# Warm-up products ahead of the first logits, an earlier gating on GpSimd, and shorter statistics for the last two tiles

## The edit

TensorE runs five calls of `keep_warm` (ten products) before the first logits. GpSimd gates the second half of the first step before it adds the bias to the first half of x_tok, not after. For each of the last two tiles GpSimd computes variance + eps and its power -1/2, two operations instead of four, and VectorE normalises both tiles with (o - mean) * rstd; ScalarE normalised the third one before. In the order lists only the beginning of TensorE's differs, the rest being wrapped anew.

```diff
-        norm_tile = [sb(f"norm_tile{k}", [P, 4]) for k in range(2)]
+        norm_tile = [sb(f"norm_tile{k}", [P, 2]) for k in range(2)]
...
             def small2_tile(k):
-                n, m = norm_tile[k - 2], moments[k - 2]
-                signal = s_small_tile[k - 2]
+                n = norm_tile[k - 2]
                 pool.wait_ge(s_stats_tile[k - 2], 2)
-                gp.tensor_scalar(n[:, 1:2], m[:, 1:2], 1.0, EPS, ALU.mult, ALU.add).then_inc(signal, 1)
-                gp.tensor_scalar(n[:, 0:1], m[:, 0:1], -1.0, 0.0, ALU.mult, ALU.add).then_inc(signal, 1)
-                pool.wait_ge(signal, 2)
-                gp.tensor_tensor(n[:, 2:3], n[:, 1:2], minus_half[:, 0:1], ALU.pow).then_inc(signal, 1)
-                pool.wait_ge(signal, 3)
-                gp.tensor_tensor(n[:, 3:4], n[:, 0:1], n[:, 2:3], ALU.mult).then_inc(s_ln_tile[k - 2], 1)
+                gp.tensor_scalar(n[:, 0:1], moments[k - 2][:, 1:2], 1.0, EPS, ALU.mult, ALU.add).then_inc(s_small_tile[k - 2], 1)
+                pool.wait_ge(s_small_tile[k - 2], 1)
+                gp.tensor_tensor(n[:, 1:2], n[:, 0:1], minus_half[:, 0:1], ALU.pow).then_inc(s_ln_tile[k - 2], 1)
...
-            bias_rows(); bias_first(0); gated(0, 1); bias_first(1); add_bias(1); small1(0, 0); gated(1, 0)
+            bias_rows(); gated(0, 1); bias_first(0); bias_first(1); add_bias(1); small1(0, 0); gated(1, 0)
...
-                if n < 2:
-                    act.wait_ge(s_ln[1], upto(s, 1))
-                    scale, bias_col = m[:, 2, n:n + 1], m[:, 3, n:n + 1]
-                else:
-                    act.wait_ge(s_ln_tile[n - 2], 1)
-                    scale, bias_col = norm_tile[n - 2][:, 2:3], norm_tile[n - 2][:, 3:4]
-                sc.activation(o[:, n, :], o[:, n, :], ACT.Identity, scale=scale, bias=bias_col).then_inc(s_last_norm2[n], 1)
+                act.wait_ge(s_ln[1], upto(s, 1))
+                sc.activation(o[:, n, :], o[:, n, :], ACT.Identity, scale=m[:, 2, n:n + 1], bias=m[:, 3, n:n + 1]).then_inc(s_last_norm2[n], 1)
...
-            norm2(7, 1); norm2(7, 2)
+            norm2(7, 1)
...
             def norm2(s, k):
                 dve.wait_ge(s_ln_tile[k - 2], 1)
-                n, o = norm_tile[k - 2], o_tok[s % ROW_BUFS][:, k, :]
-                v.tensor_scalar(o, o, n[:, 2:3], n[:, 3:4], ALU.mult, ALU.add).then_inc(s_last_norm2[k], 1)
+                o = o_tok[s % ROW_BUFS][:, k, :]
+                v.tensor_scalar(o, o, moments[k - 2][:, 0:1], norm_tile[k - 2][:, 1:2], ALU.subtract, ALU.mult).then_inc(s_last_norm2[k], 1)
...
-            stats2_tile(2); gate_v_tile(3); res2_tile(3); stats2_tile(3); norm2(7, 3)
+            stats2_tile(2); gate_v_tile(3); res2_tile(3); stats2_tile(3); norm2(7, 2); norm2(7, 3)
...
-            logits(0, 0); logits(0, 1); keep_warm(); keep_warm(); attn(0, 0); logits(1); wg_rows(); attn(0, 1)
+            keep_warm(); keep_warm(); keep_warm(); keep_warm(); keep_warm(); logits(0, 0); logits(0, 1)
+            keep_warm(); keep_warm(); attn(0, 0); logits(1); wg_rows(); attn(0, 1); keep_warm(); keep_warm()
```

More of the change, by code:

```diff
@@ L857, in _ @@
-            k_prod(7, 1); v_prod(7, 0); r_prod(7, 1); v_tile(2); v_tile(3)
+            keep_warm(); keep_warm(); keep_warm(); keep_warm(); keep_warm(); logits(0, 0); logits(0, 1)
+            keep_warm(); keep_warm(); attn(0, 0); logits(1); wg_rows(); attn(0, 1); keep_warm(); keep_warm()
+            transpose_y(0, 0); keep_warm(); keep_warm(); keep_warm(); spread(2); attn(1, 0); transpose_y(0, 1)
+            keep_warm(); k_prod(0, 0); attn(1, 1); spread(3); r_prod(0, 0); v_prod(0, 0); attn(2, 0)
@@ new lines, in _ @@
+            k_prod(0, 1); transpose_y(1, 0); r_prod(0, 1); attn(2, 1); transpose_y(1, 1); spread(4)
+            v_prod(0, 1); attn(3, 0); r_prod(1, 0); k_start(1); k_prod(1, 0); k_prod(1, 1); attn(3, 1)
+            transpose_y(2, 0); r_prod(1, 1); spread(5); v_prod(1, 0); transpose_y(2, 1); attn(4, 0)
+            v_prod(1, 1); r_prod(2, 0); k_start(2); transpose_y(3, 0); k_prod(2, 0); k_prod(2, 1); r_prod(2, 1)
+            attn(4, 1); transpose_y(3, 1); spread(6); v_prod(2, 0); attn(5, 0); r_prod(3, 0); k_start(3)
@@ new lines, in _ @@
+            transpose_y(4, 0); r_prod(3, 1); k_prod(3, 0); k_prod(3, 1); spread(7); transpose_y(4, 1)
+            v_prod(2, 1); attn(5, 1); r_prod(4, 0); v_prod(3, 0); k_start(4); attn(6, 0); k_prod(4, 0)
+            r_prod(4, 1); k_prod(4, 1); transpose_y(5, 0); v_prod(3, 1); transpose_y(5, 1); attn(6, 1)
+            v_prod(4, 0); attn(7, 0); r_prod(5, 0); r_prod(5, 1); k_start(5); transpose_y(6, 0)
+            transpose_y(6, 1); k_prod(5, 0); k_prod(5, 1); attn(7, 1); v_prod(4, 1); r_prod(6, 0); k_start(6)
@@ L860 @@
+            transpose_y(7, 0); v_prod(5, 0); k_prod(6, 0); k_prod(6, 1); r_prod(6, 1); v_prod(5, 1)
+            transpose_y(7, 1); k_prod(7, 0); v_prod(6, 0); r_prod(7, 0); v_prod(6, 1); k_prod(7, 1)
+            v_prod(7, 0); r_prod(7, 1); v_tile(2); v_tile(3)
 def kernel(L0_attn_x, L0_attn_Wg, L0_attn_bg, L0_attn_Wout, L0_attn_bout, L0_ffn_W_r, L0_ffn_W_k, L0_ffn_W_v,
```

## What the kernel has to compute

```python
g = sigmoid(x @ Wg + bg)                       # one gate per token
h[t] = (1 - g[t]) * h[t-1] + g[t] * x[t]       # scan along the sequence
y = layernorm(x + h @ Wout.T + bout)
xr = mu_r * y + (1 - mu_r) * y_prev            # y_prev: y of the token before
xk = mu_k * y + (1 - mu_k) * y_prev
out = layernorm(y + sigmoid(xr @ W_r.T) * (relu(xk @ W_k.T) ** 2 @ W_v.T))
```

## The kernel as it stood

| What | Value |
|---|---|
| Time, median of 3 runs | 138.23 us |
| Profiled execution: time | 137.84 us |
| Profiled execution: span in the trace | 135.9 us |
| TensorE busy | 122.8 us, 90% |
| VectorE busy | 106.5 us, 78% |
| ScalarE busy | 103.8 us, 76% |
| GpSimd busy | 94.7 us, 70% |
| Chain of waits that ended last: TensorE's share | 79% |

### Its profile

How to read it: one execution, slowest core, us unless ns; L and a number is a source line. 1 busy time by engine, 2 the same in 40 slices (tenths; PEclk the granted TensorE clock), 3 DMA queues, 4 the chain that set the end, 5 groups by cost and what they waited for, 6 DMA issues and landing times.

```text
span 135.9 us, 2324 instructions
## 1 busy us (share of the span) xinstructions
PE 122.8 (90%) x678; PEld 108.0 (79%) x678; DVE 106.5 (78%) x203; ACT 103.8 (76%) x208; POOL 94.7 (70%) x140
## 2 busy tenths in 40 slices
PE   0689969999999999999999999999999999999900
PEld 0377859889998899889988988899888888989800
DVE  0084999999988997989999689949748977685761
ACT  3040676986987997979897796998879979959770
POOL 2059799779899998965799498851686338356662
PEclk9999999999999999999999999999999999999996
DMA  3799999994951080008044804000400030404444
GB/s 99 193 377 357 360 276 357 335 292 179 204 194 69 0 154 5 0 0 154 5 77 81 153 2 154 0 5 6 148 0 0 25 134 0 154 0 154 150 147 171
DMA packets 13324, 17.58 MB, mean 129 GB/s; under 512 B 768, under 2 KB 10624, under 8 KB 13312
## 3 DMA queue, kind: packets, MB, share of 16 engines
q1 hardware_dynamic: 12016, 13.63, 29.3%
q0 software_dynamic: 1008, 3.67, 14.2%
q10 hardware_dynamic: 288, 0.13, 0.7%
HBM read 9.57 MB, written 4.19 MB: 101 GB/s over the span
## 4 chain that ended last, share of the span: by engine, by line
PE 79%; DMA 5%; DVE 5%; POOL 5%; issue 2%; SPq 1%; POOLq 0%; DVEq 0%
PE y_bank L813 20%; PE v_bank L824 19%; PE attn_bank L748 15%; PE k_bank L777 8%; DMA x_tok<-x 5%; PE k_bank L800 4%; PE y_bank L766 4%; PE k_bank L787 3%; PE k_bank L795 2%; PE gate_bank L730 2%; DVE hidden L569 2%; PE y_bank L763 1%; POOL gx L279 1%; POOL gx L285 1%; POOL norm_tile L335 1%
## 5 line engine op out<-in xcount | busy, mean ns | idle before, releaser
L813 PE MATMUL y_bank<-wr,mixed_r 128*128 128x256 f32 x128 | 30.1, 379 | 0.0
L824 PE MATMUL v_bank<-wv,k_act 128*128 128x256 f32 x120 | 28.4, 379 | 0.0
L813 PEld LDWEIGHTS y_bank<-wr,mixed_r 128*128 128x128 f32 x128 | 23.6, 190 | 3.1
L319 POOL TENSOR_TENSOR o_tok<-o_tok,y_tok 128x512 f32<-128x512 f32 x14 | 18.5, 1321 | 9.7 <-DVE o_tok L631 9.5
L824 PEld LDWEIGHTS v_bank<-wv,k_act 128*128 128x128 f32 x120 | 22.0, 190 | 2.5
L285 POOL TENSOR_TENSOR gx<-x_chan,gate_wide 128x512 f32<-128x512 f32 x14 | 18.6, 1362 | 1.7 <-ACT gate_wide L384 1.7
L435 ACT ACTIVATE shifted<-y_bank,one_minus_mu 128x512 f32<-128x512 f32 x24 | 15.1, 685 | 4.1 <-PE y_bank L766 4.1
L292 POOL TENSOR_TENSOR hidden_lo<-hidden,hidden_hi 128x512 fp32r<-128x512 f32 x12 | 15.8, 1331 | 3.4 <-ACT hidden_hi L400 3.4
L304 POOL TENSOR_TENSOR norm<-norm,minus_half 128x4 f32<-128x4 f32 (+1 forms) x18 | 16.8, 936 | 1.5
L569 DVE TENSOR_TENSOR_SCAN hidden<-gate_bank,hidden,gx 128x512 f32<-128x512 f32 x12 | 15.2, 1275 | 0.7 <-issue 0.5
L478 ACT ACTIVATE o_tok<-o_tok,norm 128x256 f32<-128x256 f32 x28 | 15.3, 609 | 0.0
(11 more groups left out here) (98 smaller groups left out, 275.0 us busy)
## 6 DMA issues: line engine op xcount, KB each, us to landing
x_tok<-x SPq DMA_DIRECT2D x8, 512.0 KB, 8.9
x_chan<-xT SPq DMA_DIRECT2D x7, 512.0 KB, 9.5
x_tok<-bias_tiles POOLq DMA_DIRECT2D x7, 512.0 KB, 4.8
out<-o_tok SPq DMA_DIRECT2D x7, 512.0 KB, 3.0
x_chan<-xT SPq DMA_DIRECT2D x2, 256.0 KB, 4.7
wout<-WoutT SPq DMA_DIRECT2D x1, 256.0 KB, 6.2
wk<-WkT SPq DMA_DIRECT2D x1, 256.0 KB, 8.4
wr<-WrT SPq DMA_DIRECT2D x1, 256.0 KB, 8.7
```

The source lines that it names most:

```text
L319: gp.tensor_tensor(pair(o_tok[s % ROW_BUFS], p), pair(o_tok[s % ROW_BUFS], p), pair(y_tok[s % ROW_BUFS], p), ALU.add).then_inc(s_res2, 1)
L813: last = t.matmul(y_bank[p][:, (k % 2) * C:(k % 2 + 1) * C], mixed_r[s % 2][:, h, k * P:(k + 1) * P], wr[:, h, :], start=(h == 0), stop=(h ...
L824: last = t.matmul(v_bank[:, (k % 2) * C:(k % 2 + 1) * C], k_act[s % 2][:, h, k * P:(k + 1) * P], wv[:, h, :], start=(h == 0), stop=(h == H ...
```

## Forecast, written ahead of the run

Between its first and last stages the kernel was taken as bound by TensorE, so only gains at the ends count: 138.23 - 0.8 (end) - 0.1 (start) = 137.3 us, range 136.5 to 138.3.

## Timing with the edit

Change in run time: -0.38%.

| | Before | After |
|---|---|---|
| Time, median | 138.35 us (21 runs, 137.89 to 139.09) | 137.80 us (21 runs, 137.42 to 138.78) |
| Ratio after / before, 95% interval | | 0.9962 (0.9945 to 0.9980) |
| Profiled execution: time, span | 137.84 us, 135.9 us | 137.95 us, 135.8 us |
| Time less span, mean over the runs | 1.91 us (34 runs, taken later) | 2.18 us (21 runs) |

The kernel became 0.4% faster: 0.53 us by the ratio, 0.55 us by the medians.

A forecast was written before the change was run, and what follows sets the result against it.

The forecast's parts named there:

- The likeliest class: Whole kernel: faster by over 0.5%, given a chance of 0.63.
- the one that had 0.27: Whole kernel: time within 0.5% of before, given a chance of 0.27.
- The tail's 0.8 us: Last tile: with two GpSimd operations instead of four, its normalisation starts at 132.50 instead of 133.30, 0.8 us earlier.
- The final store follows it directly: Kernel's end: the final store directly follows the last normalisation, so its 0.8 us counts in full.
- The start's 0.1 us: First step: warm-up products and earlier gating gain only 0.1 us, 0.4 us less the logits' delay.
- TensorE's order holds the stage: First step: the first attention product, at 10.62, can start only 0.4 us sooner, as its scan ended at 10.24.
- The way to the other side: Start: TensorE still slow after warm-ups, first attention product about 1.1 us late, time 138.5 us; slower by over 0.5%: 0.10.

The follow-up runs named there:

- the start alone: The kernel before with only ten warm-up products and GpSimd's gating ahead of its bias: median 137.79 us, ratio 0.9951.
- the tail alone: The kernel before with only two GpSimd operations for each of the last two tiles and VectorE normalising both: median 137.88 us, ratio 0.9975.

## Review

### Why the prediction was right in its range, and where its sum failed

**The main cause.** The start and the tail each gained, and together they gained hardly more than either alone, because the end of the program gave much of it back. The warm-up products and GpSimd's earlier gating alone took the median from 138.37 to 137.79 us, 0.58 us. The shorter tail alone took it to 137.88, 0.49 us, with an interval that includes no change. Both together took 0.55 us and not 1.07. In the traces the shorter tail brought the last normalisation 0.76 us forward in every profile that has it (4.04 to 4.05 us after the last gating began, instead of 4.80). Against that stand 0.30 us at the exit and 0.27 us outside the span, which come with the tail, and 0.44 us in the landing of the last store, which came with neither part alone (1.77 and 1.74 us from issue to landing there, 2.16 together). The sum, -0.58 - 0.76 + 0.30 + 0.27 + 0.44 = -0.33 us, does not close on the measured -0.53 us (0.9962, interval 0.9945 to 0.9980); its terms come from single traces and from medians whose intervals are some 0.3 us wide each way.

**Part of the hit was luck.** The prediction summed 0.8 us at the end and 0.1 us at the start to 137.3 us; 137.80 us lies in its range of 136.5 to 138.3. Two errors of opposite sign met there: the start gave some 0.5 us more than was counted, and some 1.0 us of give-back at the end was not counted at all. The likeliest class, faster by over 0.5%, did not come; the measured 0.4% lies in the one that had 0.27.

**The tail's 0.8 us: the mechanism and size were right.** The prediction put GpSimd's first operation at 131.60 and the last normalisation at 132.50; they began at 131.48 and 132.41.

**"The final store follows it directly": this step failed.** The store was issued 0.88 us earlier, but the end of the span came 0.14 us earlier and the time outside it grew.
- The landing: a sixth 16 KB transfer of instructions ran from 130.24 to 131.20, just as the stores began. Of the last store's sixteen shares, fifteen were done by 134.33 and one at 134.66. With the warm-up columns in three products instead of ten this transfer was gone and the landing took 1.73 us, not 2.16. The ten products alone do not bring the transfer: with four memsets added to GpSimd's list it was gone too. That the late share and the transfer ran on the same DMA engine is inferred; the trace does not name the engine. The Trainium skill ("Runtime: NRT & Kernel Launch", section "Instruction fetch mechanics") says that code is refilled in 16 KiB blocks and that crossing a block is mostly hidden; the 16 KB agree with this queue's rows (those of q14 are 8 KB), while in the changed kernel, where a block met the final stores, it was not hidden.
- The exit: all five kernels with the shortened tail and no padding show 0.5 us at the program's end, and the three others (before, the start alone, and the one with four memsets added to GpSimd's list) 0.2 us. The last of these took 136.88 us, 0.92 us below the changed kernel; the exit accounts for 0.3 of it and the landing for 0.42, and its last gating began 0.2 us sooner. It has the same operations in the tail, so the longer exit goes with the length of GpSimd's list and not with them. In all eight traces it goes with one transfer: where the exit is short, q14's last one ran before 130.2 us, and where it is long, 0.6 to 0.9 us after the end of the span. Since that is after GpSimd's late answer (0.37 to 0.40 us instead of 0.08), the trace does not show GpSimd waiting for code; why it answers late stays open.
- Outside the span: 1.88 to 1.91 us with the old tail, 2.13 to 2.20 with the new one, as means over each kernel's runs. The added memsets did not undo it; its cause stays open.

**The start's 0.1 us: the step that failed was "TensorE's order holds the stage".** The prediction let the first attention product begin at most 0.4 us earlier, since its scan had ended at 10.24, and took that product for the measure of the stage. In the changed kernel it began 1.3 us earlier, at 9.32. The logits ended at 6.22, before even the old 6.45 (the prediction's own terms, 5.4 + 1.0, give 6.4 at the least and not its 6.5), because TensorE passed to its fast rate near 4.4 us. VectorE's gating took 0.76 us instead of 1.60, which was chance and not the change: with the start alone it took 1.62 and that product began at 10.43, within the bound. Yet there too the third step's gate columns came 0.44 us sooner, at 20.03 instead of 20.47 (20.13 in the changed kernel), so the first attention product is not what holds the stage. Before, the second step's scan had waited 0.16 us for GpSimd's gating of that step, which began at 16.45; in the changed kernel that gating began at 15.67 and the wait was gone. What then held the stage was the transfer of x_tok for the third step: VectorE waited 1.77 us for it, until 14.81, and worked from there to the end of that scan with no gap over 0.04 us. Loading it ahead of wk moved that dot to 14.27, and the kernel took 137.49 us.

The small number looked right in the profiled pair (0.13 us at the last gating; 0.28 us with the start alone) and was wrong for a typical run. What makes up the rest of the 0.58 us is open. A guess is that a typical run of before is held by TensorE's slow chain more than its profile was, which took 137.84 us, half a microsecond below the median, and from which alone the forecast was worked out. Two traces without the ten products show such a hold, with the second half of x_chan late: the changed kernel without them (its logits at 7.56, the gate columns at 20.95) and the tail alone (7.58 and 20.58), against 7.20 and 20.47 in the profile of before. With the products and two loads moved up, logits as late as 7.75 were followed by columns at 19.89. Two kernels with warm-up products also scatter less (137.49 to 137.88 and 137.50 to 138.05 over 12 runs each, against 137.55 to 138.96 over 12 with the new tail alone), though the changed kernel's own runs reach from 137.42 to 138.78.

**The way to the other side**, a TensorE still slow after the warm-up products, which the prediction priced at 1.1 us, came true in one profile and cost little there. In the changed kernel's profile the fast rate came before the products ended at 5.36. In the profile with four memsets added it did not: the first logits began at 5.95, still slow, and ended only near 7.65, close to the 7.9 that the prediction had. The first attention product then began at 10.75, 0.13 us after the 10.62 of before and not 1.1, because VectorE's gating took 0.76 us there instead of 1.60 (by the difference, an estimate, it would otherwise have been 0.84 us later). VectorE's first dot now waited for TensorE and not for x_tok, and the third step's gate columns ran at 20.35, 0.22 us after the changed kernel's and 0.12 before those of before; that execution took 136.97 us.

### What to carry to other kernels

Before a forecast from one profiled execution, set its time beside the median of the runs: a profile at the fast edge may hide the stalls that the change removes. When a chain is shortened at the start, look for the transfer that will be the next to hold it. When a chain is shortened at the end, follow it past its last operation to the landing, the exit and the time outside the span, and count the instruction queues' transfers: here adding or removing a few instructions shifted a load of code into the final stores, or past the end.

### What the hardware showed that was not expected

- TensorE's warm-up records came 0.21 us apart up to 4.2 us and 0.11 us apart from 4.4 us on, the two levels of 1.2 and 2.4 GHz. The granted clock in the profile's rows reads 1.00 in both stretches, because the trace's record of it begins only at 4.36 us; the spacing of the records tells the level. Before, with its first product at 4.41, the same step came at about 10.5. The Trainium skill ("TensorE: Matmul & The Clock Gate", Part 1) has these two levels; the spacing, which halves, agrees.
- VectorE's two first gating operations took 0.76 us when GpSimd's copy of the bias began after the second of them had, or ended before the first (five profiles), and 1.60 to 1.62 us when the copy began ahead of the second (three profiles). Which of the two comes is decided by a timing of a few tenths of a microsecond, and it differed between kernels with the same code up to there. The kernel before, whose copy began at 7.33, inside the first of them:

```profile
7.16 1.60 DVE L540 TENSOR_TENSOR gx<-x_chan,gate_wide 128x256 f32<-128x256 f32 x2 [3.09 <-ACT gate_wide L382]
...
7.33 1.16 POOL L257 COPY bias_tiles<-bias 128x1024 f32<-128x1024 f32 x1 [5.80 <-DMA bias<-bout]
```

- Four one-column memsets early in GpSimd's list changed which transfers of instructions happened, on GpSimd's side and on q8 too, and the kernel took 136.88 us instead of 137.80.
